# Late loads issued by SyncE, an early one-element exponential, and new scheduler constants in a two-block attention kernel

## What was changed

The four late loads are issued by SyncE, behind its first four loads, and no longer by ScalarE. They still wait for the first half of packA. ScalarE first waits for VectorE's first memset and computes an exponential of one column, and then begins its list. In the scheduler's tables, `HANDOFF` is 260 instead of 200, the costs of QD, WVO, RSB, SUM and norm4 change, and so do seven entries of `BONUS`. The scheduler's code is the same; its result, the order of the steps on the engines, is another one.

```diff
--- before.py
+++ after.py
@@ -149,23 +149,23 @@
 
 
 
-HANDOFF = 200
+HANDOFF = 260
 CHAIN = {"exp": 600, "values": 300, "max": 700}
 LANDS = {"WQ": 4900, "K": 5000, "V": 8000, "WVO": 14000, "rhs": 14000, "abs": 14000, "QD": 5000, "Q": 5000}
 DMA_TIME, DMA_ISSUE = 2100, 600
 WARM_UP = 12
 COST = {
-    "WQ": (("pe", 800), ("dve", 200)), "K": (("pe", 860), ("act", 480), ("dve", 600)), "QD": (("pe", 870), ("act", 480), ("dve", 600)),
-    "V": (("pe", 1200), ("act", 480)), "WVO": (("pe", 590), ("dve", 330)), "RHS": (("pe", 60), ("dve", 130)),
-    "RSB": (("pe", 220), ("dve", 200)), "SUM": (("pe", 110), ("dve", 340)), "X": (("pe", 110), ("act", 160)),
-    "F": (("pe", 430), ("dve", 650)), "A": (("pe", 430), ("act", 480)), "Y": (("pe", 870), ("dve", 1150), ("pool", 910)),
-    "QX": (("pe", 110), ("act", 270)), "FF": (("pe", 110), ("dve", 1800), ("pool", 910)), "XT": (("pe", 870), ("act", 270)),
-    "KS": (("pe", 860), ("dve", 600)), "QS": (("pe", 430), ("dve", 335)), "V1": (("pe", 430), ("act", 270)),
-    "A1": (("pe", 110), ("act", 160)), "Z": (("pe", 220), ("dve", 740), ("pool", 740)), "XT3": (("pe", 110), ("act", 160)),
-    "O": (("pe", 870), ("dve", 740), ("pool", 740)),
-    "own": (("pool", 1000),), "rot": (("pool", 950),), "hi": (("act", 370),), "lo": (("dve", 470),), "heads": (("pool", 1000),), "heads_hi": (("pool", 1000),), "gelu": (("act", 1350),),
-    "split": (("dve", 480),), "norm1": (("dve", 2560),), "norm2": (("dve", 260),), "norm3": (("dve", 260), ("pool", 420)),
-    "norm4": (("dve", 260),), "rhs": (("dve", 2040),), "abs": (("act", 960),), "ternary": (("pool", 1500),),
+    "WQ": (('pe', 800), ('dve', 200)), "K": (('pe', 860), ('act', 480), ('dve', 600)), "QD": (('pe', 870), ('act', 480), ('dve', 750)),
+    "V": (('pe', 1200), ('act', 480)), "WVO": (('pe', 590), ('dve', 297)), "RHS": (('pe', 60), ('dve', 130)),
+    "RSB": (('pe', 198), ('dve', 200)), "SUM": (('pe', 110), ('dve', 336)), "X": (('pe', 110), ('act', 160)),
+    "F": (('pe', 430), ('dve', 650)), "A": (('pe', 430), ('act', 480)), "Y": (('pe', 870), ('dve', 1150), ('pool', 910)),
+    "QX": (('pe', 110), ('act', 270)), "FF": (('pe', 110), ('dve', 1800), ('pool', 910)), "XT": (('pe', 870), ('act', 270)),
+    "KS": (('pe', 860), ('dve', 600)), "QS": (('pe', 430), ('dve', 335)), "V1": (('pe', 430), ('act', 270)),
+    "A1": (('pe', 110), ('act', 160)), "Z": (('pe', 220), ('dve', 740), ('pool', 740)), "XT3": (('pe', 110), ('act', 160)),
+    "O": (('pe', 870), ('dve', 740), ('pool', 740)), "own": (('pool', 1000),), "rot": (('pool', 950),), "hi": (('act', 370),),
+    "lo": (('dve', 470),), "heads": (('pool', 1000),), "heads_hi": (('pool', 1000),), "gelu": (('act', 1350),), "split": (('dve', 480),),
+    "norm1": (('dve', 2560),), "norm2": (('dve', 260),), "norm3": (('dve', 260), ('pool', 420)), "norm4": (('dve', 325),),
+    "rhs": (('dve', 2040),), "abs": (('act', 960),), "ternary": (('pool', 1500),),
 }
 
 
@@ -358,10 +358,10 @@
 
 
 BONUS = {
-    "X": 200000, "F": 5000, "ternary": 20000, "XT": 5000, "Z": 5000, "split": 60000, "WVO": 10000, "abs": -100000, "V1":
-    5000, "norm1": 10000, "KS": 20000, "A": 60000, "FF": 5000, "norm2": 10000, "Y": 10000, "V": 5000, "norm4": 200000,
-    "norm3": -100000, "lo": 200000, "heads": -5000, "SUM": -5000, "gelu": 10000, "QX": 60000, "A1": -20000, "XT3": -100000,
-    "own": -10000, "rot": 60000,
+    "X": 200000, "F": 5000, "ternary": 20000, "XT": 5000, "Z": 5000, "split": 60000, "WVO": 10000, "abs": -100000, "V1": 200000,
+    "norm1": 5000, "KS": 20000, "A": 60000, "FF": 5000, "norm2": 10000, "Y": 10000, "V": 5000, "norm4": 200000, "norm3": -100000, "lo": 10000,
+    "heads": -5000, "SUM": -5000, "gelu": 7000, "QX": 60000, "A1": -20000, "XT3": -100000, "own": 100000, "rot": 60000, "Q": -20000,
+    "exp": 5000,
 }
 HOLDS = 200000
 ORDER = engine_orders()
@@ -548,6 +548,11 @@
             sp.dma_start(xT[:, 0:512], xT_d[:, 0:512]).then_inc(in_x0, 16)
             sp.dma_start(packA[:, half:], packA_d[:, half:]).then_inc(in_A1, 16)
             sp.dma_start(xT[:, 512:], xT_d[:, 512:]).then_inc(in_x1, 16)
+            sp.wait_ge(in_A0, 16)
+            sp.dma_start(packB[:, :], packB_d).then_inc(in_B, 16)
+            sp.dma_start(xr[:, :, :], xr_d.rearrange("(t p) d -> p t d", p=P)).then_inc(in_xr, 16)
+            sp.dma_start(rope[:, :, :, :], rope_d).then_inc(in_rope, 16)
+            sp.dma_start(b2[:, :], b2_d.rearrange("(a n) -> a n", a=1).to_broadcast([P, D])).then_inc(in_b2, 16)
             for _, name, arg in ORDER["sp"]:
                 if name == "Q":
 
@@ -789,11 +794,8 @@
                 act.activation(dst, src, ACT.Copy).then_inc(free_sem(name, arg), 1)
 
 
-            act.wait_ge(in_A0, 16)
-            act.dma_start(packB[:, :], packB_d).then_inc(in_B, 16)
-            act.dma_start(xr[:, :, :], xr_d.rearrange("(t p) d -> p t d", p=P)).then_inc(in_xr, 16)
-            act.dma_start(rope[:, :, :, :], rope_d).then_inc(in_rope, 16)
-            act.dma_start(b2[:, :], b2_d.rearrange("(a n) -> a n", a=1).to_broadcast([P, D])).then_inc(in_b2, 16)
+            act.wait_ge(warm_ready, 1)
+            act.activation(table[:, :], scratch[:, 0, 0:1], ACT.Exp)
             for kind, *a in ORDER["act"]:
                 if kind == "exp":
                     e = a[0]
```

## What the kernel has to compute

```python
x = _layernorm(x + attn0(x))   # 8 heads of 128, 2 key/value heads through a latent of 32, causal softmax
x = _layernorm(x + ffn0(x))    # x and a 128x128 weight rounded to int8 by absmax scales, product, scaled back
x = _layernorm(x + attn1(x))   # 16 heads of 8, rotary embedding on q and k, causal softmax, W_O
x = _layernorm(x + ffn1(x))    # ternary W1 (512x128), bias, exact gelu, ternary W2 (128x512), bias
```

## The kernel as it stood

| | |
|---|---|
| median of 3 runs | 251.0 us (250.36 to 252.67) |
| profiled execution | 250.52 us, span of its slowest core 248.8 us |
| TensorE (PE) busy | 223.5 us, 90% of the span |
| VectorE (DVE) busy | 172.8 us, 69% |
| ScalarE (ACT) busy | 120.4 us, 48% |
| GpSimd (POOL) busy | 77.9 us, 31% |
| chain that ended last | PE 59%, DVE 19%, issue 7%, POOL 7%, ACT 3%, ACTq 3%, DMA 2% |

### Its profile

One profiled execution on the slowest core, in us unless ns is written; L12 is line 12 of the kernel. 1 busy time (PEld: TensorE's weight loads), 2 busy tenths in 40 slices (PEclk: granted clock), 3 DMA queues, 4 the chain that ended last, 5 costly groups with the idle time before them and its releaser, 6 DMA issues.

```text
span 248.8 us, 4763 instructions; the slowest of 8 cores (243.5 to 248.8 us)
## 1 busy us (share of the span) xinstructions
PE 223.5 (90%) x1524; PEld 130.5 (52%) x1524; DVE 172.8 (69%) x571; ACT 120.4 (48%) x237; POOL 77.9 (31%) x131
## 2 busy tenths in 40 slices
PE   7588789996999999899999999999699999996963
PEld 3365445572448445475356447567456565553552
DVE  0166999889669989969877869999528777510242
ACT  0225443444145356426535537665355777787420
POOL 8200110499421162811361323334541111121132
PEclk9968999999579999999999999999958999999975
DMA  6994004320000000132132132200023100000000
GB/s 164 269 118 178 3 15 105 76 67 3 3 0 0 4 11 1 33 83 67 33 78 66 34 79 55 61 1 3 8 76 79 36 1 3 4 3 0 0 21 21
DMA packets 9783, 11.57 MB, mean 47 GB/s; under 512 B 2450, under 2 KB 7442, under 8 KB 9490
## 3 DMA queue, kind: packets, MB, share of 16 engines
q1 hardware_dynamic: 8192, 7.91, 12.4%
q10 hardware_dynamic: 1472, 3.15, 5.4%
q0 software_dynamic: 96, 0.23, 0.6%
HBM read 4.59 MB, written 0.26 MB: 20 GB/s over the span
## 4 chain that ended last, share of the span: by engine, by line
PE 59%; DVE 19%; issue 7%; POOL 7%; ACT 3%; ACTq 3%; DMA 2%; POOLq 0%; DVEq 0%
PE ps_st L769 13%; PE ps_s L753 12%; PE ps_acc L719 9%; PE ps_acc L711 8%; DVE scratch L1186 4%; PE ps_pt L699 2%; DVE mx L1189 2%; PE ps_pt L693 2%; PE ps_pt L641 2%; DMA packA<-packA_in 2%; ACTq L795 2%; DVE x L1009 1%; POOL tern L969 1%; POOL tern L967 1%; PE ps_pt L614 1%
## 5 line engine op out<-in xcount | busy, mean ns | idle before, releaser
L804 ACT ACTIVATE probs<-ps_st 128x512 f32<-128x512 f32 x152 | 85.1, 597 | 51.6 <-PE ps_st L769 51.1
L1186 DVE CUSTOM_DVE_ANT_0 scratch<-ps_s,causal 128x256 f32<-128x256 f32 (+3 forms) x128 | 63.6, 518 | 10.3 <-PE ps_s L753 8.8
L908 POOL TENSOR_SCALAR_AFFINE_SELECT probs<-probs 128x512 f32<-128x512 f32 (+1 forms) x40 | 22.0, 554 | 96.1 <-ACT probs L804 95.4
L1189 DVE TENSOR_REDUCE mx<-ps_s 128x1 f32<-128x512 f32 x64 | 43.9, 686 | 9.4 <-PE ps_s L753 9.3
L753 PE MATMUL ps_s<-KT,queries 96*128 96x512 f32 (+2 forms) x96 | 35.9, 432 | 2.2 <-DVE mx L1189 1.0
L719 PE MATMUL ps_acc<-probs,V 128*64 128x512 f32 x128 | 36.1, 646 | 1.7 <-POOL probs L908 1.7
L753 PE MATMUL ps_s<-KF,queries 100*128 100x512 f32 (+1 forms) x96 | 34.8, 402 | 0.4 <-DVE mx L1186 0.3
L769 PE MATMUL ps_st<-queries,KF 102*128 102x512 f32 x80 | 33.8, 461 | 0.7 <-DMA queries<-mrow 0.6
L769 PE MATMUL ps_st<-queries,KT 98*128 98x512 f32 x72 | 29.6, 440 | 0.8 <-DMA queries<-mrow 0.8
L753 PEld LDWEIGHTS ps_s<-KT,queries 96*128 96x128 f32 x96 | 18.2, 203 | 16.2 <-DVE mx L1186 7.8
L711 PE MATMUL ps_acc<-probs,V 128*9 128x128 f32 x640 | 25.6, 281 | 1.1 <-POOL probs L908 1.1
(11 more groups left out here) (143 smaller groups left out, 272.1 us busy)
## 6 DMA issues: line engine op xcount, KB each, us to landing
queries<-QHLm SPq DMA_DIRECT2D x48, 64.0 KB, 2.0
queries<-QHL SPq DMA_DIRECT2D x24, 64.0 KB, 2.0
KF<-QHL SPq DMA_DIRECT2D x48, 32.0 KB, 1.9
packB<-packB_in ACTq DMA_DIRECT2D x1, 1477.0 KB, 12.8
rope<-rope_in ACTq DMA_DIRECT2D x1, 1024.0 KB, 17.7
xT<-xT_in SPq DMA_DIRECT2D x2, 256.0 KB, 5.5
xr<-xr_in ACTq DMA_DIRECT2D x1, 512.0 KB, 15.6
packA<-packA_in SPq DMA_DIRECT2D x1, 368.0 KB, 3.9
```

The source lines that it names most:

```text
L804: act.activation(probs[:, e % PROBS_RING, :], ps_st[e % ST_RING][:, :], ACT.Exp, scale=SCALE[GROUPS[E_STEPS[e][0]][0]]).then_inc(st_free, 1)
L908: return pool.affine_select(out=view, in_=view, compare_op=ALU.is_ge, fill=0.0, base=0, pattern=[[0, heads], [1, P]], channel_multiplier=-1)
L1186: dve.tensor_tensor_reduce(out=scratch[:, m % 2, 0:w], in0=src, in1=(causal0, causal1)[l][:, 512 - w:512], scale=1.0, scalar=LOWEST, op0=A ...
L1189: dve.reduce_max(dst, src, axis=AX.X).then_inc(s_free, 1)
```

## On the chip

Run time went down by 3.0%.

The changed kernel took 243.7 us (median of 4 runs, 241.98 to 245.5) against 251.25 us before: a ratio of 0.9695, with a 95% interval of 0.9595 to 0.9795. Timed once more on another occasion it took 245.22 us against 250.08 us, 0.9765 (0.9665 to 0.9865). By these medians the gain is 4.9 to 7.6 us.

The account below looks back on a forecast made before the run. ScalarE's late first key copy was taken to hold TensorE in the opening, with TensorE and VectorE nearly full from 25 to 50 us. 251.0 - 3.6 - 1.7 + 0.3 was given as 245.4 us; predicted 245.5 us, range 240 to 251.

Parts of the forecast that it names:

- the 0.3 us that were meant as a charge: SyncE's queue: first row-maxima transfers may wait behind the loads; up to 3 us could wait, 0.3 us charged.
- ScalarE was held by its own issues; freeing it saves 3.6 us: Opening: first key copy can start near 8.7 us instead of 12.28 us, 3.6 us less, all on the path.
- The part about the table: Opening: ScalarE's 1.28 us table load, after its load issues, is to move into the warm-up.
- The clock regained, 1.7 us: 14 to 25 us: low clock cost TensorE 3.4 us; half, 1.7 us, counted back because VectorE limits it.
- The three terms of the opening: Opening: 3.6 us from the earlier copy, 1.7 us from the clock, less 0.3 us for SyncE's queue.
- The first maxima transfer near 20 us, and a possible wait in SyncE's queue: First maxima transfers, issued at 25.34 us before, ready near 20 us; loads ahead, landing near 23.4 us, could delay them.
- The new constants count as zero: Every engine's list: permuted order counted as zero but uncertain; could remove or add an episode like 59 to 71 us.
- The slower case, one more idle gap with a slow clock: New order opens another gap, about 7 us, giving about 252.5 us; slower by over 1% had chance 0.13.

## Afterwards

### Why the prediction held, and which of its terms were mis-sized

The prediction was 245.5 us, with a range of 240 to 251 us; the kernel took 243.7 us, and 245.22 us when it was timed again. The gain is 4.9 to 7.6 us, and its main cause is the freed opening: with the late loads issued by SyncE, the early exponential added and the old orders kept, the kernel went from 250.1 to 246.31 us (ratio 0.9867, 0.9807 to 0.9927), 3.8 us less by the medians and 3.3 us by the ratio. The rest is the new order, 1.1 to 4.3 us beside the freed opening. The prediction's sum was added up wrongly: 251.0 - 3.6 - 1.7 + 0.3 is 246.0 us, and 245.4 subtracts the 0.3 us that were meant as a charge. It came out close partly by luck: what was forecast for the opening was too large by 1.2 us or more, and the order, put at zero, made up for it.

- **ScalarE was held by its own issues; freeing it saves 3.6 us.** Right. The key copy that TensorE waits for came late because ScalarE was still issuing the late loads. Before, ScalarE issued loads until 10.96 us and loaded its table for 1.28 us, and the first key copy started at 12.28 us; after, it started at 8.66 us. With the opening freed and the old orders kept, the lead was still 3.8 us at the last copy out of the accumulator bank on the slowest cores, and 3.1 us by the median over the cores. The part about the table was only half right: it is the place of the issues that mattered, since without the early exponential the table load of the changed kernel started at 0.79 us all the same, and the kernel took 244.0 us beside 245.22 us with it. The Trainium skill ("ScalarE: Activation LUTs", section "What ACT_TABLE_LOAD costs") gives a table load 1283 ns of its own; the trace agrees, 1.28 us. The Trainium skill ("ScalarE: Activation LUTs", section "Table sets: the hidden batching unit") says that cheap functions such as copy come in every set; the traces agree with that, with one load ahead of the first copy in the kernel before, none ahead of its first exponential, and a second one only for the gelu near the end.
- **The clock regained, 1.7 us.** Mis-sized. Half of what the low clock behind the opening's pause cost was to come back. The slow stretch from 14 to 18 us went (clock 1.00 instead of 0.51), but another pause came in its place: TensorE waited 2.46 us ahead of 21.00 us, and the clock from 18 to 25 us was 0.76, where it had been 0.79. The three terms of the opening, 3.6 + 1.7 - 0.3 = 5.0 us, measured 3.8 us together by the medians.
- **The first maxima transfer near 20 us, and a possible wait in SyncE's queue.** The forecast was that the first move of row maxima would be ready near 20 us and might then wait behind the loads in SyncE's queue. With the old orders and the opening freed it did go out at 19.5 to 21.7 us; on one core its scores began 3.7 us after the issue (19.75 to 23.49 us), as before (25.34 to 29.02 us), so the loads ahead did not hold it. In the changed kernel the time failed and so did the reason: that transfer was issued at 25.35 us, as late as before. The new order puts it behind two more query rounds, and packB, the largest of the late loads, landed at 17.98 us, while ScalarE (2.06 us) and VectorE (0.35 us) stood in their lists waiting for it, with the query copies behind. With the two users of packB moved later in their lists of the changed kernel the transfer went out at 21.51 us and the clock from 18 to 25 us was 1.00, and yet the kernel took 243.37 us, which cannot be told from the changed kernel; in the traces about 1 us of that lead was left at the first accumulator copy. So this miss cost the forecast about 1 us by the traces, less than the timings resolve: VectorE, which holds the moved work too, was busy for 23.31 of 25 us in the stretch behind. The Trainium skill ("DMA: Bandwidth & Descriptors", section "Issuing engines are not separate DMA queues") says that transfers run on the same 16 DMA engines whichever engine issues them; the trace agrees in so far as packB took 12.8 us to land when ScalarE issued it and 13.4 us when SyncE did.
- **The new constants count as zero.** This step failed. With the new order alone, and the loads left on ScalarE, the ratio to the kernel before was 0.9962 (0.9926 to 0.9998), about 1 us on the slowest core and 2.5 us by the mean span over the cores; beside the freed opening the order brought 1.1 to 4.3 us, 3.3 us by that mean. One piece of it is known: with only the first 23 entries of GpSimd's list in the new order, masks of exponentials ahead of ternary steps, the kernel took 248.86 us (0.9945, 0.9917 to 0.9974), 1.2 us less, and from 59 to 71 us TensorE's clock was 1.00 on five of eight cores, against 0.62 to 0.86 on all eight before. By the median over the cores of the profiled executions the changed kernel led the kernel with the opening alone by 5.1 us at the last copy out of the accumulator bank and by 4.2 us at the end. Which other entries of the lists make the lead was not isolated. Nor can it be said that the order needs the freed opening to pay: the intervals of its worth alone and beside it overlap, and by the mean span the two are 2.5 and 3.3 us.
- **The slower case, one more idle gap with a slow clock.** It did not outweigh the gain. One new gap came, the 2.46 us ahead of 21.00 us, where the clock had been low before too. The gap around 60 us was there before, and the changed kernel kept it on some cores: on the slowest core of one profile (TensorE busy for 0.90 of 3 us, then a clock of 0.50) and not on that of the other. On seven of the 16 cores of both profiles the clock from 59 to 71 us was 1.00, on none of eight before.

### What to carry to other kernels

An engine that has a first link of the critical chain to do should not issue large loads ahead of it: read its sequencer's rows, not only its busy time (ScalarE computed nothing until 10.99 us, and from 4.68 us on it was issuing loads). A gain won at the start is kept only as far as the next landing or the busiest engine allows, so look for the next thing that the earlier arrival will wait for, and price the whole stretch by the engine that is full there. A reordering can lead by 7 us at the tenth of twelve copies and by 4 us at the end: measure the lead where the same work is left, up to the end, and over all cores. When the metric is the slowest core, one core with a slow stretch can hide most of what the others gain: the order alone took 2.5 us off the mean span and 1 us off the time, with a mean clock of 0.92 to 0.93 on its slowest cores and 0.94 over all.

### What was not expected of the hardware

The issue that stalls moved with the queue: on ScalarE the third of four load issues took 3.73 us and the fourth 1.63 us, on SyncE the third took 0.83 us and the fourth 4.40 us, while SyncE had nothing else to do. And the eight cores of one execution of the changed kernel differed from 59 to 71 us: the mean clock was 1.00 on five, 0.86 on two and 0.72 on one. Behind the last copy out of the accumulator bank the same 56 products took 10.13 us on three cores and 13.89 us on another, at clocks of 0.94 to 0.97 and 0.67. A comparison of the slowest cores alone in such a stretch would blame or praise the order wrongly.
